# Moving the load of the second key chunk past a block's end, with two value products, an own norm and two sets of transposes reordered

## The chip, the cores and the metric

The kernel runs on the 8 NeuronCores of one Trainium2 chip. The cores hold the same program and exchange nothing; each computes the whole first layer and an eighth of the tokens of the second. The metric is the device time in microseconds of the slowest core.

On each core five engines run their own instruction streams in order and meet at semaphores: TensorE (PE, matrix products and transposes into PSUM), VectorE (DVE), ScalarE (ACT), GpSimd (POOL) and SyncE (SP), which here only issues DMA transfers. An engine that waits for a semaphore holds back everything behind it in its stream.

## The reference

Two layers over 2,048 tokens of width 128, 16 heads of width 8. Layer 0 adds causal softmax attention and a ternary feed-forward network; layer 1 adds a linear attention and, side by side with it, a block of causal softmax attention followed by a mixture of 8 experts.

```python
x = L0_attn_x
xn = _layernorm(x, axis=-1)
x = x + _L0_attn_ref(xn, ...) + _L0_ffn_ref(xn, ...)
xn = _layernorm(x, axis=-1)
x = x + _L1_attn_ref(xn, ...) + _L1_ffn_ref(xn, ...)
...
# _L1_attn_ref: linear attention; q, k rotated, then relu
vk = jnp.einsum('bhke,bhkd->bhed', v_pad, k)
num = jnp.einsum('bhed,bhld->bhle', vk, q)
attn = num[..., :-1] / (num[..., -1:] + EPS)
...
# _L1_ffn_ref: softmax attention on rmsnorm(xn), rotated q and k, then the experts
h = x + _attention(_rmsnorm(x, g1), wq, wk, wv, wo)
y = h + _moe(_rmsnorm(h, g2), w_router, wg, wu, wd)
```

## The kernel before

The 2,048 tokens are four chunks of 512, taken in the order 3, 2, 1, 0 (`ORDER`); a number n in layer 1 is a place in that order. The program is three blocks one behind the other: layer 0 (its front and `attention` with the plan `EVERY`), layer 1 (`layer1_front` and `attention` with `OWN_PLAN`), and `experts`. Between two blocks all engines meet at a barrier, and no engine starts in the next block before the last one has arrived.

In `attention` one list of events sets the order on every engine. Units (row maxima, transposes, norms, projections) go through PSUM slots: PE makes unit u, DVE uses it, both in the list's order. Scores go to ACT for the exponential, POOL clears the masked corner of a diagonal tile, PE multiplies by the values, and ACT moves the finished context out of PSUM (`move`, L1064). The plan's search makes the list; `with_extras` then puts further units behind a given number of products. Those units are `EarlyKeys`: while layer 0 still runs its last products, the first two chunks of layer 1's keys and values are made. For each of these chunks: transposes of the normed tokens (`hid`), key products (`key0`, `key1`, L1320), a value product (`val`, L1322, copied out by DVE at L1329), the sum of the two rotated halves on POOL (`add`, L1338), and a split of the fp32 keys into three bf16 parts by ACT casts and DVE subtractions (`high`, `rest`, `middle`, `lowest`, L1343 to L1351). SP then writes the parts to DRAM (`store`, L94), and loads them from there into `ks`, in the layout that the score products need (`stage`, L102). A load waits until its write has landed (`e1_stored`). In the kernel before, the second chunk's load is the last thing that SP does in the block (`early.stage_rest`), and the parts of both chunks lie in `queries_home`, whose space the next block uses again.

`layer1_front` does the remaining two key chunks (places 2 and 3), the queries of the core's own 256 tokens, and keys and values of the linear attention. Its streams are written by hand:

- DVE: the norms of chunk 3, then the own tokens' norm (`statistics(dve, 0, 3)`, `normalise(dve, 0, 3)`, and the same with 1, the second norm), whose root POOL takes in `norms.spread`. Then per unit (`UNITS = (2, None, 3)`; None is the own queries) a rotation (`rotate`, L1616 or L1619), and the two subtractions of the split (L1626, L1631). Last the rotations of the linear queries and keys (L1638 to L1652).
- PE: transposes of `hid`, a gather of the own tokens (L1449), key products (L1471), value products (L1481), the own tokens' transposes (`own_columns`, L1458), transposes of `xn` (L1442), the linear products (L1514, L1494).
- ACT: the moves of these out of PSUM and the two bf16 casts of each unit's split (`part`, L1537). POOL adds the halves (L1604) in the order of units.
- SP: the load of `own_tables` (`sooner`, into the space called `gates`), seven further loads (`later`), then for each unit the write of its parts and the load back.

When the linear keys are rotated, DVE goes on to the row maxima of the second attention (L1117).

## Time and profile before

| | us |
|---|---|
| median of 3 timed runs (664.89 to 668.04) | 666.88 |
| the profiled execution, device time | 665.13 |
| span of its slowest core (core 6; the eight: 657.6 to 663.4) | 663.4 |
| DVE busy on core 6 | 522.8 (79%) |
| PE busy on core 6 | 586.3 (88%) |
| ACT, POOL busy on core 6 | 396.8 (60%), 120.9 (18%) |

The span runs from the first to the last instruction of a core; the device time of the same execution is 1.7 us longer. Busy shares are means over a program of very different stages, so a stage is read from its own stretch. All rows below are of core 6, from the stretch 465 to 525 us, where layer 0 ends and layer 1's front runs, and two rows of the later handover to the experts.

### The profile page before, as it was taken

The numbers are of one execution on the slowest core, as the hardware profiler recorded it, in microseconds if no ns is written. First come the engines' busy times: TensorE is split into PE (matmuls) and PEld (weight loads), VectorE is DVE, ScalarE is ACT, GpSimd is POOL, SyncE is SP. The second block draws the span as 40 slices with busy tenths as digits, with TensorE's granted clock in tenths as the row PEclk, the third lists the DMA queues.
The fourth block names the chain that finished last, engine by engine and source line by source line (L and its number), as shares of the span: only waits on it lengthen the run. The fifth ranks groups of instructions, "written<-read, shape, count | busy, mean of one in ns | idle before, by whom it ended". The sixth has DMA issues, their size and how long they took to land. (4 is left out here: it accounts for less than half of the span.)

```text
span 663.4 us, 12957 instructions; the slowest of 8 cores (657.6 to 663.4 us)
## 1 busy us (share of the span) xinstructions
PE 586.3 (88%) x4978; PEld 272.1 (41%) x4978; DVE 522.8 (79%) x1070; ACT 396.8 (60%) x907; POOL 120.9 (18%) x163
## 2 busy tenths in 40 slices
PE   3788889999999999999999999979566778997598
PEld 1433443232423243332333344435354325664497
DVE  4767899999999989998999988875663789860344
ACT  2521148798886969788898868664212315745242
POOL 4683330211101010101101111234231300000000
PEclk9777899999998989998999999987777859997599
DMA  5896520000000000000003000000494700242000
GB/s 135 224 239 149 122 62 1 1 1 1 3 1 2 1 2 1 1 1 3 1 1 127 3 2 1 4 2 1 108 156 134 137 1 11 88 128 67 1 1 9
DMA packets 35541, 32.12 MB, mean 48 GB/s; under 512 B 7156, under 2 KB 33924, under 8 KB 35220
## 3 DMA queue, kind: packets, MB, share of 16 engines
q1 hardware_dynamic: 31288, 23.95, 16.1%
q10 hardware_dynamic: 4192, 7.34, 3.5%
q8 instruction: 40, 0.66, 0.4%
q14 instruction: 21, 0.17, 0.1%
HBM read 21.17 MB, written 9.96 MB: 47 GB/s over the span
## 5 line engine op out<-in xcount | busy, mean ns | idle before, releaser
L1117 DVE TENSOR_REDUCE a_part_max<-psum 128x1 f32<-128x512 f32 (+5 forms) x624 | 395.9, 697 | 30.3 <-PE psum L920 16.3
L1043 ACT ACTIVATE a_probs<-psum 128x512 f32<-128x512 f32 (+8 forms) x768 | 331.3, 529 | 114.9 <-PE psum L974 66.2
L910 PE MATMUL psum<-ks,queries 48*128 48x512 bf16 (+3 forms) x736 | 193.5, 372 | 17.5 <-DVE a_part_max L1117 13.4
L974 PE MATMUL psum<-queries,ks 50*128 50x512 bf16 (+15 forms) x896 | 175.4, 323 | 6.9 <-DMA queries<-a_max_rows 4.7
L996 PE MATMUL psum<-a_probs,values 128*9 128x512 f32 (+15 forms) x1792 | 173.3, 473 | 4.2 <-POOL a_probs L1079 3.3
L910 PEld LDWEIGHTS psum<-ks,queries 48*128 48x128 bf16 x736 | 52.3, 94 | 165.6 <-DVE a_part_max L1117 144.0
L974 PEld LDWEIGHTS psum<-queries,ks 50*128 50x128 bf16 x896 | 56.2, 95 | 73.1 <-ACT a_probs L1043 44.2
L1079 POOL TENSOR_SCALAR_AFFINE_SELECT a_probs<-a_probs 128x512 f32<-128x512 f32 x64 | 40.9, 640 | 223.1 <-ACT a_probs L1043 223.0
L996 PEld LDWEIGHTS psum<-a_probs,values 128*9 128x9 f32 x1792 | 29.4, 89 | 46.3 <-issue 27.8
L920 PE MATMUL psum<-future,rows 64*128 64x128 bf16 (+2 forms) x384 | 45.0, 219 | 0.0
L920 PEld LDWEIGHTS psum<-future,rows 64*128 64x128 bf16 x384 | 31.4, 97 | 11.9 <-issue 1.2
L1053 ACT ACTIVATE hidden<-psum 128x512 f32<-128x512 f32 x16 | 9.8, 610 | 25.1 <-PE psum L1007 25.1
L1099 POOL TENSOR_TENSOR x<-a_down_out,x 128x128 f32<-128x128 f32 x16 | 7.9, 492 | 84.4 <-ACT a_down_out L1058 84.4
L1093 POOL TENSOR_TENSOR hidden<-hidden 128x512 f32<-128x512 f32 x16 | 16.7, 1045 | 35.3 <-ACT hidden L1053 35.3
L931 PE MATMUL psum<-ident,a_ctx_rows 128*128 128x36 f32 x144 | 20.4, 289 | 2.6 <-ACT a_ctx_rows L1064 2.6
L931 PEld LDWEIGHTS psum<-ident,a_ctx_rows 128*128 128x128 f32 x144 | 19.1, 205 | 6.9 <-issue 2.6
L1007 PE MATMUL psum<-cols,fcT 128*128 128x512 f32 x32 | 21.6, 761 | 0.0
L1807 ACT ACTIVATE moe_silu<-psum 128x256 f32<-128x256 f32 x24 | 9.0, 384 | 20.3 <-PE psum L1788 14.5
L1013 PE MATMUL psum<-projT,hidden 128*128 128x128 f32 x128 | 19.8, 302 | 0.0
L980 PE MATMUL psum<-late_rows,rows 64*128 64x32 bf16 x256 | 18.8, 178 | 0.0
L1847 DVE TENSOR_TENSOR moe_hidden<-psum,moe_silu 128x256 f32<-128x256 f32 x24 | 10.0, 423 | 10.8 <-ACT moe_silu L1807 10.8
L1058 ACT COPY a_down_out<-psum 128x128 f32<-128x128 f32 x16 | 4.4, 275 | 23.4 <-PE psum L1013 23.3
(216 smaller groups left out, 508.7 us busy)
## 6 DMA issues: line engine op xcount, KB each, us to landing
ks<-parts SPq DMA_DIRECT2D x16, 384.0 KB, 7.6
parts<-a_probs SPq DMA_DIRECT2D x8, 384.0 KB, 3.4
queries<-parts SPq DMA_DIRECT2D x8, 384.0 KB, 6.1
parts<-a_probs SPq DMA_DIRECT2D x8, 256.0 KB, 3.9
queries<-in_tables ACTq DMA_DIRECT2D x1, 2048.0 KB, 7.5
gates<-in_wg ACTq DMA_DIRECT2D x1, 1536.0 KB, 8.4
ups<-in_wu ACTq DMA_DIRECT2D x1, 1536.0 KB, 9.2
parts<-a_probs SPq DMA_DIRECT2D x8, 128.0 KB, 4.2
```

The lines of the kernel that those rows point to most:

```text
L910: ins = pe.matmul(ps[:, bank + b, m * w:(m + 1) * w], qs[rows(half, False), cq, 2 * j + pr, i * P:(i + 1) * P], ks[rows(half, False), 2 * ...
L920: ins = pe.matmul(ps[:, bank + b, 0:len(prs) * w].rearrange("p (m w) -> p m w", w=w)[:, :, masked + after:], c["rows64"][these, part], hid ...
L931: ins = pe.matmul(ps[:, bank, i * HR:(i + 1) * HR], ctx_rows[:, n % 2, i * P:(i + 1) * P], heads_of_rows, start=True, stop=True)
L974: ins = pe.matmul(bank[:, m, skip:W], ks[rows(half, True), 2 * j + pr, t * P:(t + 1) * P], qs[rows(half, True), cq, 2 * j + pr, skip:W], s ...
L980: ins = pe.matmul(bank[:, :, skip:skip + masked], c["rows64"][these, part], late_rows(these, part, HB), start=False, stop=part == 1, skip_ ...
L996: ins = pe.matmul(ps[32 * g:32 * g + D + 1, O0, skip:W], values[:, t, HQ * j + g, :], probs[:, k % RING, g % 2, g // 2, skip:W], start=(t ...
L1007: ins = pe.matmul(ps[:, bank_of(b), :], fcT[:, what * P:(what + 1) * P], cols[:, n * CH:(n + 1) * CH], start=True, stop=True)
L1013: ins = pe.matmul(ps[:, bank_of(b), 0:P], relu[:, g, what * P:(what + 1) * P], projT[:, g, :], start=(g == 0), stop=(g == G - 1))
L1043: act.activation(probs[:, k % RING, half, prs[0]:prs[-1] + 1, skip:W], ps[:, bank_of(b), :].rearrange("p (h q) -> p h q", h=HB)[:, :, skip:W],
L1079: pool.affine_select(out=corner, in_=corner, compare_op=ALU.is_ge, fill=0.0, base=0, pattern=[[0, 2], [0, 2], [1, masked]], channel_multip ...
L1093: pool.tensor_tensor(relu[:, g, :], relu[:, g, :], relu[:, g, :], ALU.mult).then_inc(squared, 1)
L1117: dve.tensor_reduce(part_max[live, b, :, kc].rearrange("p (h m i) -> p h m i", h=2, m=2)[:, halves[0]:halves[-1] + 1, prs[0]:prs[-1] + 1, ...
```

## The change

Five edits, all around the end of the first block and in the front of the second:

1. The load of the second early key chunk (two DMAs, with the wait for its write) leaves the end of layer 0's block. SP issues it in layer 1's front instead, behind `own_tables` and ahead of the seven `later` loads. As the write may then still be reading while the next block runs, its source moves from `queries_home` to the space of `tern`, which is free by then.
2. The value product of the first early chunk moves from behind the eighth product after the last turn to the eleventh; that of the second from behind the ninth to behind the last norm unit (place `None`).
3. On DVE in the front the first unit's rotation moves behind the own tokens' statistics, and the own norm's last step ahead of the first subtraction. On POOL the own norm's second root stands ahead of the first addition.
4. On PE the transposes of `xn` for places 0 and 1 move from behind the last value product to behind the first, ahead of the own tokens' transposes; the wait for the `later` loads stays where it was.
5. On ACT the moves follow: both `xn` columns ahead of the first cast, the own columns behind the second cast, the last value move behind the third unit's first cast.

```diff
@@ with_extras
                 placed += [("unit", entry) for place, entry in self.extras if place == after]
+            if step == ("unit", ("norm", len(self.jobs) - 1, None)):
+                placed += [("unit", entry) for place, entry in self.extras if place is None]
@@ EVERY
-                     (8, ("key0", 1, None)), (8, ("key1", 1, None)), (8, ("val", 0, None)), (9, ("val", 1, None))])
+                     (8, ("key0", 1, None)), (8, ("key1", 1, None)), (11, ("val", 0, None)), (None, ("val", 1, None))])
@@ attention, sync
-            if early:
-                early.stage_rest(sp)
@@ layer1_front, sync
-        for items, there in ((sooner, sooner_in), (later, later_in)):
-            for dst, src in items:
-                sp.dma_start(dst, src).then_inc(there, 16)
+        for dst, src in sooner:
+            sp.dma_start(dst, src).then_inc(sooner_in, 16)
+        stage_last(sp)
+        for dst, src in later:
+            sp.dma_start(dst, src).then_inc(later_in, 16)
@@ tensor
         value_products(2)
+        pe.wait_ge(cols_moved, NC - FIRST)
+        transposes(xn, xn_ready, 0, turned_xn)
+        transposes(xn, xn_ready, 1, turned_xn)
         own_columns()
         keys(UNITS.index(None))
         keys(UNITS.index(3))
         value_products(3)
-        pe.wait_ge(cols_moved, NC - FIRST)
         pe.wait_ge(later_in, LATER)
-        transposes(xn, xn_ready, 0, turned_xn)
-        transposes(xn, xn_ready, 1, turned_xn)
@@ gpsimd
-        for step in range(norms.EARLY, 7):
+        for step in range(norms.EARLY, 8):
             norms.spread(pool, step)
         for m in range(U + 1 + NC):
-            if m == 1:
-                norms.spread(pool, 7)
@@ build
-            early_parts = queries_home[:, H // 2 * CH:H // 2 * CH + EarlyKeys.CHUNKS * 3 * CH].rearrange("p (n r q) -> p n r q", n=EarlyKeys.CHUNKS, r=3)
+            early_parts = [home[:, 0:3 * CH].rearrange("p (r q) -> p r q", r=3) for home in (
+                queries_home[:, H // 2 * CH:2 * (H // 2) * CH], tern[:].rearrange("p y g d -> p (y g d)").bitcast(BF16))]
```

SP around the end of layer 0's block, before; `parts` is the DRAM scratch of the split keys, and `gates` the space in which `own_tables` lands:

```order
L94 DMA parts<-queries 128x3x512 [waits e1_split]
L94 DMA parts<-queries 128x2x512
L94 DMA parts<-queries 128x512
L102 DMA ks<-parts 48x8x512 [waits e1_stored0]
L102 DMA ks<-parts 48x8x512
L102 DMA ks<-parts 48x8x512 [waits e1_stored1]
L102 DMA ks<-parts 48x8x512
L864 UNCONDITIONAL_BRANCH [waits a0_max_loaded1,a0_max_loaded0]
L865 UNCONDITIONAL_BRANCH [waits barrier_Pool_Activation_PE_DVE_SP_release]
L1417 DMA gates<-in_own_tables 128x4x256
L1417 DMA wl<-in_linear_weights 128x640
```

And the same place now; the two branches are the way out of the block and through the barrier:

```order
L94 DMA parts<-tern 128x3x512 [waits e1_split]
L94 DMA parts<-tern 128x2x512
L94 DMA parts<-tern 128x512
L102 DMA ks<-parts 48x8x512 [waits e1_stored0]
L102 DMA ks<-parts 48x8x512
L866 UNCONDITIONAL_BRANCH [waits a0_max_loaded1,a0_max_loaded0]
L867 UNCONDITIONAL_BRANCH [waits barrier_Pool_Activation_PE_DVE_SP_release]
L1416 DMA gates<-in_own_tables 128x4x256
L102 DMA ks<-parts 48x8x512 [waits e1_stored1]
L102 DMA ks<-parts 48x8x512
L1419 DMA wl<-in_linear_weights 128x640
```

The wait for `e1_stored1` and its two loads have moved from ahead of the barrier to behind it, with one load ahead of them.

DVE in layer 1's front, from the second norm of chunk 3 to the first unit's split, as a difference (`xn_own` and `hid_mine` are the own tokens' first and second norm; the L1616 rows are the first unit's rotation):

```order
-L1616 SCALAR_TENSOR_TENSOR queries<-psum,queries 128x512
-L1616 SCALAR_TENSOR_TENSOR gates<-psum,queries 128x512
 L1279 TENSOR_SCALAR xn_own<-x_own,n_mv,n_rstd 128x128 x2
 L1243 BN_STATS n_st<-xn_own 128x6 x2
...
 L1254 TENSOR_TENSOR n_var<-n_mv,n_square 128x2
+L1616 SCALAR_TENSOR_TENSOR queries<-psum,queries 128x512
+L1616 SCALAR_TENSOR_TENSOR gates<-psum,queries 128x512
+L1276 SCALAR_TENSOR_TENSOR hid_mine<-xn_own,n_rstd,g 128x128 x2
 L1626 TENSOR_TENSOR queries<-queries,parts 128x512
-L1276 SCALAR_TENSOR_TENSOR hid_mine<-xn_own,n_rstd,g 128x128 x2
 L1631 TENSOR_TENSOR parts<-queries,parts 128x512
```

The own norm no longer stands behind the rotation, nor its last step behind the first subtraction.

ACT in the front before, from the second move of `hid` columns on (`own_cols` the own tokens' columns, `ups` behind L1547 the `xn` columns, `parts` the casts of the three units in order, 256 wide those of the own queries):

```order
L1530 COPY ups<-psum 128x512
L1537 CAST parts<-queries 128x512
L1541 COPY values<-psum 128x64x8
L1567 COPY own_cols<-psum 128x512
L1537 CAST parts<-queries 128x512
L1537 CAST parts<-queries 128x256
L1541 COPY values<-psum 128x64x8
L1537 CAST parts<-queries 128x256
L1537 CAST parts<-queries 128x512
L1547 COPY ups<-psum 128x512 x2
L1537 CAST parts<-queries 128x512
L1551 COPY v_lin<-psum 128x4x128
```

And now:

```order
L1532 COPY ups<-psum 128x512
L1543 COPY values<-psum 128x64x8
L1549 COPY ups<-psum 128x512 x2
L1539 CAST parts<-queries 128x512 x2
L1572 COPY own_cols<-psum 128x512
L1539 CAST parts<-queries 128x256 x2
L1539 CAST parts<-queries 128x512
L1543 COPY values<-psum 128x64x8
L1539 CAST parts<-queries 128x512
L1553 COPY v_lin<-psum 128x4x128
```

The `xn` columns have gone to the front, the own columns behind both casts of the first unit, and the second value move behind the third unit's first cast.

## Rows read from the trace of the kernel before

**Rows 1.** Timeline, SP, 460 to 520 us: start, duration, line, what, times.

```profile
481.88 0.41 SPq L1417 DMA_DIRECT2D gates<-in_own_tables  x1
...
483.66 10.19 SPq L1417 DMA_DIRECT2D blocks<-in_blocks  x1
...
496.48 0.43 SPq L1417 DMA_DIRECT2D late_rows<-in_late_rows  x1
```

**Rows 2.** Timeline, SP, 480 to 560 us: second early load, query load.

```profile
480.53 0.82 SPq L102 DMA_DIRECT2D ks<-parts  x2
...
514.50 1.23 SPq L102 DMA_DIRECT2D queries<-q_parts  x2
```

**Rows 3.** Timeline, DVE, 460 to 510 us: last work of layer 0.

```profile
470.51 0.68 DVE L1329 COPY values<-psum 128x512 f32<-128x512 f32 x1
...
477.57 0.69 DVE L1173 TENSOR_TENSOR x<-psum,x 128x512 f32<-128x512 f32 x1 [2.23 <-PE psum L959]
481.92 0.87 DVE L1243 BATCH_NORM_STATS2 n_st<-x 128x6 f32<-128x128 f32 x4 [3.66 <-PEq L864]
```

**Rows 4.** Timeline, DVE, 618 to 625 us: the handover to the experts.

```profile
620.63 0.42 DVE L1173 TENSOR_TENSOR hid_own<-psum,xn_own 128x256 f32<-128x256 f32 x1 [1.38 <-PE psum L959]
621.59 0.48 DVE L1851 BATCH_NORM_STATS2 n_st<-hid_own 128x6 f32<-128x128 f32 x2 [0.53 <-PEq L864]
```

**Rows 5.** Timeline, PE, 425 to 500 us: first early value product.

```profile
465.65 1.05 PE L1322 MATMUL psum<-wf,p_flat 128*128 128x128 f32 x8
```

**Rows 6.** Timeline, ACT, 463 to 479 us: cast and move at layer 0's end.

```profile
470.17 0.62 ACT L1343 CAST queries<-p_flat 128x512 bf16<-128x512 f32 x1 [0.51 <-POOL p_flat L1338]
470.69 0.58 ACT L1064 COPY a_ctx_rows<-psum 128x512 f32<-128x512 f32 x1
```

**Rows 7.** Timeline, DVE, 460 to 510 us: norms in layer 1's front.

```profile
484.76 1.12 DVE L1279 TENSOR_SCALAR xn<-x,n_mv,n_rstd 128x128 f32<-128x128 f32 x4 [1.56 <-POOL n_rstd L1269]
...
489.16 0.49 DVE L1243 BATCH_NORM_STATS2 n_st<-x_own 128x6 f32<-128x128 f32 x2 [1.57 <-ACT x_own L1562]
...
492.50 0.69 DVE L1616 SCALAR_TENSOR_TENSOR queries<-psum,queries 128x512 f32<-128x512 f32 x1 [1.54 <-DMA gates<-in_own_tables]
...
493.70 1.54 DVE L1279 TENSOR_SCALAR xn_own<-x_own,n_mv,n_rstd 128x128 f32<-128x128 f32 x2
```

**Rows 8.** Timeline, DVE, 498 to 545 us: second and third unit, front's end.

```profile
502.52 0.42 DVE L1619 TENSOR_TENSOR queries<-psum,gates 128x256 f32<-128x256 f32 x1 [0.92 <-PE psum L1471]
...
504.55 0.43 DVE L1626 TENSOR_TENSOR queries<-queries,parts 128x256 f32<-128x256 f32 x1 [1.27 <-ACT parts L1537]
...
507.35 0.68 DVE L1616 SCALAR_TENSOR_TENSOR queries<-psum,queries 128x512 f32<-128x512 f32 x1
...
523.47 0.27 DVE L1176 MEMSET psum<- 128x256 f32 x1
```

**Rows 9.** Timeline, PE, 498 to 545 us: own columns to linear products.

```profile
498.62 0.69 PE L1458 MATMUL psum<-ident,hid_mine 128*128 128x128 f32 x2 [6.39 <-DVE hid_mine L1276]
...
500.41 2.07 PE L1471 MATMUL psum<-own_cols,wf 128*128 128x256 f32 x4 [0.68 <-ACT own_cols L1567]
...
506.76 1.10 PE L1514 MATMUL psum<-own_cols,wl 128*128 128x256 f32 x4
511.16 5.36 PE L1494 MATMUL psum<-wl,ups 128*128 128x256 f32 x16 [3.31 <-ACT ups L1547]
```

**Rows 10.** Timeline, ACT, 498 to 545 us: two moves in the front.

```profile
506.08 0.59 ACT L1541 COPY values<-psum 128x512 f32<-128x512 f32 x1 [1.57 <-PE psum L1481]
...
514.83 0.59 ACT L1551 COPY v_lin<-psum 128x512 f32<-128x512 f32 x1 [2.72 <-PE psum L1494]
```

**Rows 11.** Timeline, POOL, 428 to 500 us: first unit's addition.

```profile
493.87 1.29 POOL L1604 TENSOR_TENSOR queries<-queries,gates 128x512 f32<-128x512 f32 x1 [2.81 <-DVE gates L1616]
```

**Rows 12.** Stretches: busy of PE, PEld, DVE, ACT, POOL; granted clock; DMA; GB/s.

```profile
504.00:505.00 1.00, 1.00 (x4) 0.52 (x3) 0.43 (x1) 0.40 (x1) 0.08 (x1) 0.86 0.87 293
...
511.00:512.00 1.00, 0.84 (x2) 0.75 (x3) 0.35 (x1) 1.00 (x3) 0.00 (x0) 0.55 0.56 125
```

More of the change, by code:

```diff
@@ L1297, with __init__ @@
     CHUNKS = 2
-    def __init__(self, core, ps, norms, first_in, sooner_in, wf, tables, ident, values, cols, flat, turn, parts, parts_dram, rows_of, k_staged):
+    def __init__(self, core, ps, norms, first_in, sooner_in, wf, tables, ident, values, cols, flat, turn, parts, parts_dram, rows_of, k_staged, stored):
         self.ps, self.norms, self.first_in, self.sooner_in, self.wf, self.tables, self.ident = ps, norms, first_in, sooner_in, wf, tables, ident
@@ L1304, in __init__ @@
             core.sem(f"e1_{n}") for n in ("added", "high", "rested", "middle", "split"))
-        self.stored = [core.sem(f"e1_stored{n}") for n in range(self.CHUNKS)]
+        self.stored = stored
         self.staged = 0
@@ L1342, in part @@
         act.wait_ge(ready, n + 1)
-        act.copy(self.parts[:, n, which, :], source[:, n, :]).then_inc(made, 1)
+        act.copy(self.parts[n][:, which, :], source[:, n, :]).then_inc(made, 1)
     def subtract(self, dve, name, n):
@@ L1563, in scalar @@
         columns(3)
+        value_move(2)
+        xn_columns(0)
+        xn_columns(1)
         part(0, 0)
-        value_move(2)
+        part(0, 1)
         act.wait_ge(own_turned, 1)
         act.copy(own[:].rearrange("p y q -> p (y q)"), ps[:, 7, :]).then_inc(own_moved, 1)
-        part(0, 1)
         part(1, 0)
-        value_move(3)
         part(1, 1)
         part(2, 0)
-        xn_columns(0)
-        xn_columns(1)
+        value_move(3)
         part(2, 1)
@@ L1662, in vector @@
         dve.wait_ge(sooner_in, SOONER)
-        rotate(0)
         norms.normalise(dve, 0, 3)
         norms.statistics(dve, 1, 3)
+        rotate(0)
+        norms.normalise(dve, 1, 3)
         rest_of(0)
-        norms.normalise(dve, 1, 3)
         lowest(0)
@@ L1910, in build @@
         first_in, sooner_in = core.sem("first_in"), core.sem("sooner_in")
+        early_stored = [core.sem(f"e1_stored{n}") for n in range(EarlyKeys.CHUNKS)]
         queries_home = core.sb("queries", [P, NC * H // 2 * CH], BF16)
@@ L1961, in build @@
                       loads_after={2 * NQ - 1: load_tables},
-                      network=(cols, fcT, projT, hidden, tern, m1, uT, gate, tern_made), aside=norms.early(), roots=norms.spread, early=early,
+                      network=(cols, fcT, projT, hidden, tern, m1, uT, gate, tern_made), aside=norms.early(), roots=norms.spread, early=early_keys,
                       between={14 * (i + 1): split for i, split in enumerate(late)})
```

16 lines of the change are left out of this document (8 added, 8 removed).

## The prediction, made before the changed kernel was run

> **What bounds the kernel now.** I read the busy shares first: DVE 79%, PE 88%, neither full, so a stage must be read by itself. Then the timeline of each engine around the end of layer 0's block, and of the front behind it, looking for what each engine waits for. The reader should see three things.
>
> First, the barrier. DVE finishes layer 0 at 477.57 + 0.69 = 478.26 us, and starts the front only at 481.92, after 3.66 us [rows 3]. What came last is SP: the second early load starts at 480.53 and takes 0.82 to issue, so SP leaves at 481.35, and its first DMA of the next block is at 481.88, 0.53 later [rows 1, 2]. Where DVE itself is the last to arrive, at the experts, the next block starts 621.59 - 621.05 = 0.54 after it [rows 4]. So layer 0's block ends 3.1 us later than its arithmetic, for a load that nothing needs yet.
>
> Second, the own tokens' norm. DVE stands 1.54 us for `own_tables`, then rotates the first unit, and only then norms the own tokens [rows 7]; PE idles 6.39 us until `hid_mine` is there at 498.62 [rows 9]. The queries, the linear products and the row maxima hang on this.
>
> Third, from there on a chain goes between DVE, POOL, ACT and PE, with every engine mostly waiting: rotation of the second unit at 502.52, of the third at 507.35, linear products at 511.16, their first value move at 514.83, and the front's end at 523.47, where DVE goes into the maxima without a gap worth naming [rows 8, 9, 10]. I count the front from its start at 481.9: own columns 16.7, own key products 18.5, second rotation 20.6, third rotation 25.5, linear products 29.3.
>
> **Edit 1, the load past the barrier.** SP's last work in the block is now the first chunk's load, which follows the last write without waiting for it, so DVE's last addition is last to arrive, and the start is 0.54 behind it. The two DMAs do not vanish: 0.82 of issue on SP goes into the front, with the wait for the write. Queued behind them on SP are the seven `later` loads and the first unit's write. `own_tables` now goes out ahead of the second early load rather than behind it; it was waited for until 492.50, issued at 481.88, so it took 10.6 [rows 1, 7]. Even with the same 10.6 it lands at 10.6 in the front, when DVE asks for it at 492.50 - 1.54 - 481.9 = 9.1; with one early load fewer in the queue I take it to be there, so the 1.54 goes (bounds: nothing gained, all gained).
>
> **Edit 2, the value products.** Each costs PE 1.05 and DVE a copy of 0.68 [rows 3, 5]. Out of the way, the last scores start 1.0 earlier. The gain reaches ACT's move of the last context only through POOL: ACT stands for POOL's second addition until 470.17, casts, and moves behind it at 470.69 [rows 6]. That addition waits for POOL's last mask, which hangs on the last scores, so it comes about 1.0 earlier too. Against this, the second copy now stands on DVE between the last norm and the last flip: +0.68. Net: DVE ends 0.4 earlier (bounds: 0.7 later, if the addition does not move; 1.0 earlier, if the copy hides). The products themselves lie in PE's waits. So the front starts at 478.26 - 0.4 + 0.54 = 478.4, against 481.9: **-3.5** (-4.1 to -2.4).
>
> **Edit 3, the own norm.** Before, from its normalisation at 493.70 to `hid_mine` at 498.62 it took 4.92, with 1.54 for the two normalisations, beside POOL's addition [rows 7, 9, 11]. Four such took 1.12 where POOL was still [rows 7], so two take 0.56; I take that, as POOL has nothing but the roots there. The rotation (492.50 to 493.70, 1.2) moves to where the root on POOL was waited for, and costs little. New: 9.1 + 0.1 + 4.92 - 0.98 = 13.1 in the front, against 16.7 (bound 14.1).
>
> **Edits 4 and 5, the streams behind it.** PE's own columns are then ready, but ACT copies them only behind both casts of the first unit. Its rotation ends at about 13.1 - 0.7 = 12.4; then POOL's addition 1.29 [rows 11], a cast 0.62 [rows 6], a subtraction 0.68 as any DVE operation of 512 [rows 3], a cast 0.62, the copy 0.59 [rows 10], and hand-overs: 16.3. The own key products start there, against 18.5: **-2.2**. This is where 1.4 of edit 3's 3.6 is lost.
>
> From the second rotation to the third it was 507.35 - 502.52 = 4.83 [rows 8]. In it, ACT's value move at 506.08, which waited 1.57 for PE, stood ahead of a cast whose input was ready at 504.55 + 0.43 = 504.98 [rows 8, 10]. The move now comes later; the cast can start at 505.0 rather than about 506.5: **-1.5**, leaving 3.3.
>
> From the third rotation to the linear products it was 3.81, ended by ACT's column moves [rows 8, 9]. These moves are now done early, but the linear query products, done at 506.76 before, share their bank with the value move, which comes behind the third unit's first cast. So: 3.3 to the cast's end, 0.5 for the value move, and the query products on the path, 2.1 at the low clock or 1.1 at the high one [rows 9]: 5.9 or 4.9. The first linear products then took 514.83 - 511.16 = 3.67, the clock being 0.55 at their start, PE having idled 3.31 us [rows 9, 10, 12]; now the query products run ahead of them, so that the clock rises earlier within them: 2.5 (bounds 1.8 and 3.7). In sum 8.4 against 7.48: **+0.9**.
>
> The transposes of `xn` lie in PE's idle 6.39 us, and cost the path nothing unless the own norm overtakes them: they can end at 11.5 in the front, the norm comes at 13.1.
>
> **The TensorE clock.** Four own key products took 2.07 at 500.41, four of the same shape 1.10 at 506.76 [rows 9]: the clock was at 1.2 GHz at the first and 2.4 at the second, and rose between 504 and 505 (0.86) [rows 12]. Ahead of 500.41 PE had done only transposes since its idle stretch. In the new order `xn` transposes fill part of that stretch. I take the own key products at 2.07 as before; at 1.10 the sum would be 1.0 better.
> The Trainium skill, "TensorE: Matmul & The Clock Gate", Part 4 (PE-mode transpose), says that transposes do not count as work for releasing the full clock. By that rule, moving them forward wins nothing and the sum is -6.3; if they did count, -7.3. The rows at 498.62 and 500.41 agree with the rule, though they do not prove it.
>
> **The sum.** -3.5 - 2.2 - 1.5 + 0.9 = -6.3. The linear rotations, maxima, products and experts behind follow their inputs and shift as a whole: the front's end goes from 523.5 to 517.2. The profiled execution took 665.13, so 658.8. It lies 1.75 below the median of the runs shown, and a median is forecast: 666.88 - 6.3 = 660.6. By the bounds: start -4.1 to -2.4, front -5.2 (all clock terms) to -0.6 (slow normalisation, slow linear products, `own_tables` late): 657.5 to 663.9.
>
> **Rivals.**
> *The clock is kept up.* PE's gaps shrink at the barrier (4 us to about 1.5), in the front's middle and ahead of the query products. Own key products 2.07 to 1.10, query products the same, and the gather, for whose result DVE waits 1.57 [rows 7], could each give 1.0 to 1.5. For it: less idle PE. Against: the own products still stand behind 16.3 - 13.1 = 3 us with transposes alone. Time: -7.5 to -9, about 658.6.
> *The loads hold the linear stage.* SP sat 10.19 us in issuing `blocks`, and the last `later` load went out at 496.48 [rows 1]. They had landed by 506.76, when the products behind that wait ran [rows 9]; more the rows do not say. The new order needs them at 478.4 + 25 = 503.5. If they land no earlier than 506.8, 3.3 of the gain is lost: -3.0, 663.9. For it: the same bytes in one queue, now with a wait ahead of them. Against: the queue starts earlier, and SP was through with `blocks` at 493.85, 12 us before the products.
> *The queries come late, and it is slower.* SP's stall in `blocks` delays the first unit's write, everything behind it on SP, and last the query load, issued at 514.50 to 515.73 before [rows 2]; it must land before the first maximum. In the new order that is due at 517.2, and the load goes out at about 506. Each us past the point where it lands at 517.2 costs one; at 523.5 the whole gain is gone, and past 526.8 the kernel is slower by 0.5%. That needs SP some 13 us behind its new schedule. Against it: SP has no such amount of work, and its slack before the first write was 4 us.
> *The start does not move*, since something else than SP holds the barrier: -2.8 alone, 664.1. Against it: the 0.53 above.
>
> **Chances.** A measurement of this kernel tells about 0.5% (3.3 us) from no change. Forecast (-5 to -7.3): 0.50. Clock: 0.25. Held by loads, or another part lost (-2.5 to -5): 0.19, of which 0.07 within 0.5%. Start unmoved: 0.03, within. Slower: 0.03. That makes faster 0.87, within 0.10, slower 0.03. The range 656.8 to 663.9 leaves out the slower case, the best of the clock case and the worst of the others.
>
> **What would show it.** SP's front starts about 0.5 behind DVE's last addition, and PE's and DVE's gaps at the barrier shrink from 3.66 to below 0.7. `own_tables` is no longer what a rotation waits for. Own columns are transposed at about 13 in the front, the own key products start at 16.3, third rotation at 21.7, first linear value move at 30.1, front's end 38.8. If own key products take 1.1, the clock rival is right. If PE waits for a DMA ahead of the linear query products, the loads hold it. What would make it wrong: a DVE or POOL wait that I put beside other work (the root, the addition) coming out on the path, or a start that follows something other than DVE.

## The result, and the profile after

The changed kernel takes 663.4 us in the median against 666.8 of before (21 runs each). The ratio is 0.9941 [0.992, 0.9962], so 3.9 us less (2.5 to 5.3). Measured again on another chip the ratio was 0.9921 [0.9892, 0.9949]. The sign and the range were right, but 663.4 lies near the slow end of the range (663.9): 6.3 was forecast, and 3.9 falls into the band of 2.5 to 5 that had a chance of 0.19, not into that of the sum (5 to 7.3, chance 0.50). The profiles can say where part of the rest is. In the ratios and means here, runs in which one die was disturbed are left out, and of one profile (edits 1 and 2) the two disturbed cores.

The spans of the eight cores come first, in the profiled execution of the changed kernel:

```profile
core 0: 663.4 us, clock 0.897
core 1: 650.9 us, clock 0.924
core 2: 654.4 us, clock 0.914
core 3: 658.6 us, clock 0.909
core 4: 653.0 us, clock 0.916
core 5: 655.3 us, clock 0.922
core 6: 646.7 us, clock 0.926
core 7: 659.4 us, clock 0.907
```

They lie 16.7 apart, and the metric is the largest. The slowest core is no longer the one whose rows were read before, so stages must be compared on all eight. This one execution took 665.2, no less than the 665.1 of before's: on its slowest core, 0, layer 0 was already late ahead of everything that was edited (its last but one addition starts at 460.9 us, on before's slowest core at 455.5). Here is a typical one, core 3: DVE at the handover and in the front (start, duration, line, what, idle time before it and what ended it):

```profile
479.34 0.69 DVE L1173 TENSOR_TENSOR x<-psum,x 128x512 f32<-128x512 f32 x1 [1.31 <-PE psum L959]
480.58 0.87 DVE L1243 BATCH_NORM_STATS2 n_st<-x 128x6 f32<-128x128 f32 x4 [0.54 <-PEq L866]
...
490.29 0.60 DVE L1279 TENSOR_SCALAR xn_own<-x_own,n_mv,n_rstd 128x128 f32<-128x128 f32 x2 [0.21 <-POOL n_rstd L1269]
...
492.00 0.69 DVE L1616 SCALAR_TENSOR_TENSOR queries<-psum,queries 128x512 f32<-128x512 f32 x1
...
493.23 1.62 DVE L1276 SCALAR_TENSOR_TENSOR hid_mine<-xn_own,n_rstd,g 128x128 f32<-128x128 f32 x2
...
502.64 0.68 DVE L1616 SCALAR_TENSOR_TENSOR queries<-psum,queries 128x512 f32<-128x512 f32 x1
...
519.74 0.27 DVE L1176 MEMSET psum<- 128x256 f32 x1
```

PE on the same core, at the barrier and from the own tokens' transposes to the linear products, and ACT's first linear value move:

```profile
480.81 1.09 PE L1444 MATMUL psum<-ident,hid 128*128 128x128 f32 x4 [1.51 <-PEq L866]
...
494.90 0.44 PE L1460 MATMUL psum<-ident,hid_mine 128*128 128x128 f32 x2 [2.67 <-DVE hid_mine L1276]
...
497.26 2.07 PE L1473 MATMUL psum<-own_cols,wf 128*128 128x256 f32 x4 [1.70 <-ACT own_cols L1572]
...
506.55 1.37 PE L1516 MATMUL psum<-own_cols,wl 128*128 128x256 f32 x4 [4.00 <-ACT values L1543]
507.71 5.08 PE L1496 MATMUL psum<-wl,ups 128*128 128x256 f32 x16
...
511.10 0.59 ACT L1553 COPY v_lin<-psum 128x512 f32<-128x512 f32 x1 [3.81 <-PE psum L1496]
```

The local picture is the forecast one. The wait at the barrier is 0.54 where it was 3.66 [rows 3]; the rotation at 492.00 waits for nothing where it stood 1.54 for `own_tables` [rows 7]; counted from the front's start at 480.58, the own key products come at 16.7 (16.3 forecast), the third rotation at 22.1 (21.7), the front's end at 39.2 (38.8), against 18.5, 25.5 and 41.6 before [rows 8, 9].

To see all cores, I cut each core's DVE timeline at five rows: the start of the last but one addition of layer 0 (`x<-psum,x`), the end of the last, the first statistic of the front, the MEMSET at its end, and the first statistic of the experts. The table gives means over the eight cores of one profiled execution, in us, with the experiments below ("again" is the same kernel in another execution). The last column counts the cores on which the granted clock is at 0.5 about 39 to 43 us behind the front's end, inside the second attention. "Cores" is the mean of all cores over all runs of that kernel; beside these, before has 661.0 to 661.5 on each of four chips.

| kernel | ratio to before | cores | tail of layer 0 | handover | front | attention | low at 39 to 43 |
|---|---|---|---|---|---|---|---|
| before | | | 22.7 | 3.3 | 41.8 | 96.8 | 0 |
| before, again | 1.0013 [0.9995, 1.0032] | 661.0 | 22.7 | 3.6 | 41.4 | 96.4 | 0 |
| changed | 0.9941 [0.992, 0.9962] | 656.1 | 21.6 | 0.5 | 39.0 | 96.6 | 1 |
| changed, again | 0.9921 [0.9892, 0.9949] | 657.0 | 22.4 | 0.5 | 39.0 | 98.0 | 5 |
| edit 1 | 0.9945 [0.9923, 0.9968] | 657.4 | 22.7 | 0.5 | 41.1 | 96.6 | 0 |
| edit 2 | 0.9986 [0.9969, 1.0002] | 660.0 | 22.6 | 2.5 | 42.2 | 96.1 | 0 |
| edits 3 to 5 | 0.999 [0.997, 1.0011] | 660.7 | 22.7 | 3.4 | 40.3 | 98.2 | 5 |
| edits 1, 2 (profile: six cores) | 0.9906 [0.9874, 0.9937] | 657.0 | 22.1 | 0.5 | 41.2 | 96.5 | 0 |
| value move early | 0.9892 [0.9855, 0.9928] | 654.6 | 22.1 | 0.5 | 36.2 | 99.8 | 5 |
| products as filler | 0.9911 [0.9876, 0.9946] | 655.8 | 22.5 | 0.5 | 38.8 | 97.5 | 4 |
| transposes as filler | one execution | | 22.2 | 0.5 | 38.4 | 97.7 | 4 |
| attention filled | 0.9896 [0.9835, 0.9958] | 656.1 | 22.4 | 0.5 | 38.8 | 97.5 | 0 |
| three steps | 0.987 [0.9816, 0.9925] | 654.2 | 22.2 | 0.5 | 35.9 | 97.8 | 1 |
| three steps and filler | 0.9882 [0.9852, 0.9912] | 652.3 | 22.2 | 0.5 | 36.1 | 97.3 | 1 |

Over the two profiles of each kernel the change is -0.7 in the tail, -2.9 at the handover, -2.6 in the front, and +0.6 in the attention behind it, in which nothing was edited. The first three were forecast at -0.4, -3.1 and -2.8; the fourth at nothing. So in the mean of the cores the attention is where the forecast and the profiles part.

What happens in those 39 to 43 us is seen by comparing two cores of one execution, the changed kernel run again. The stretches begin 35, 39 and 43 us behind each core's front end (core 1: 515.7, core 6: 517.1). Columns: busy of PE, PEld, DVE, ACT, POOL; granted clock; DMA share; GB/s. Core 6:

```profile
552.00:556.00 4.00, 3.02 (x77) 1.72 (x77) 3.46 (x5) 1.00 (x5) 0.00 (x0) 1.00 0.12 16
556.00:560.00 4.00, 3.66 (x52) 2.32 (x50) 3.58 (x4) 3.84 (x9) 0.00 (x0) 1.00 0.97 339
560.00:564.00 4.00, 4.00 (x76) 2.35 (x73) 3.92 (x4) 2.47 (x7) 0.00 (x0) 1.00 0.14 48
```

Core 1:

```profile
551.00:555.00 4.00, 3.12 (x80) 1.60 (x78) 3.46 (x5) 1.56 (x8) 0.00 (x0) 1.00 0.02 5
555.00:559.00 4.00, 3.39 (x40) 2.31 (x42) 3.53 (x4) 2.77 (x6) 0.00 (x0) 0.77 0.96 295
559.00:563.00 4.00, 4.00 (x61) 1.79 (x55) 2.74 (x3) 1.92 (x5) 0.00 (x0) 0.81 0.29 102
```

Both do the same instructions with the same lull of PE in the first stretch (3.0 and 3.1 of 4 us busy). On core 1 the clock then falls and PE becomes the bound: in the third stretch DVE is busy 2.7 instead of 3.9. The five cores that show this take 99.0 for the attention, the other three 96.2.

The lull itself is no news: before has it too (PE busy 2.9 of 4 us on core 6, 35.5 us behind its front's end), with the clock at 1.00. What differs is the clock ahead of it. On both cores the granted clock is 0.5 for 23.9 us from shortly behind the front's end. Core 6 has it back at 25.1 us behind the front's end, core 1 at 27.8. Here is a stretch of 1 us on each, about 26 us behind the front's end, core 6 first:

```profile
543.00:544.00 1.00, 1.00 (x22) 0.48 (x15) 0.87 (x2) 0.38 (x1) 0.00 (x0) 1.00 0.00 0
542.00:543.00 1.00, 1.00 (x14) 0.13 (x4) 0.38 (x1) 0.04 (x1) 0.00 (x0) 0.50 0.00 0
```

And PE behind its longest wait in the lull, on core 6 37.8 us behind the front's end, on core 1 39.0:

```profile
554.92 0.39 PE L910 MATMUL psum<-ks,queries 48*128 48x512 bf16 x2 [0.72 <-DVE a_part_max L1117]
554.71 0.39 PE L910 MATMUL psum<-ks,queries 48*128 48x512 bf16 x2 [0.73 <-DVE a_part_max L1117]
```

So core 1 has lost 1.2 us of its 2.6 ahead of the lull, and the rest behind it. When the clock comes back tells the cores apart in all kernels of the table whose attention is unchanged: on 62 profiled cores it came back within 26.3 us of the front's end, and none shows the low stretch; on 26 it came back at 26.8 to 28.3, and 24 of these show it. All 40 cores with the front in its old order are among the 62. Why the new order brings the clock back later on some cores is not shown.

The tail of layer 0 splits the same way. PE on core 6, from its wait for ACT's context move to the last output product:

```profile
470.89 1.05 PE L931 MATMUL psum<-ident,a_ctx_rows 128*128 128x36 f32 x8 [1.32 <-ACT a_ctx_rows L1064]
471.77 1.14 PE L1322 MATMUL psum<-wf,p_flat 128*128 128x128 f32 x8
...
475.56 1.13 PE L959 MATMUL psum<-wo,a_ctx_cols 128*128 128x128 f32 x8 [2.21 <-DVE a_ctx_cols L1153]
```

And on core 1:

```profile
468.20 1.73 PE L931 MATMUL psum<-ident,a_ctx_rows 128*128 128x36 f32 x8 [1.32 <-ACT a_ctx_rows L1064]
469.74 2.05 PE L1322 MATMUL psum<-wf,p_flat 128*128 128x128 f32 x8
...
473.55 2.05 PE L959 MATMUL psum<-wo,a_ctx_cols 128*128 128x128 f32 x8 [0.90 <-DVE a_ctx_cols L1153]
```

The same wait of 1.32, and behind it every product at half the pace on one core and at full pace on the other. Four of the eight cores end the tail in 21.5 to 21.7, four in 23.1 to 23.2; before, all sixteen took 22.7. The four that lose the clock here are among the five that lose it in the attention.

### The profile page after: what moved, and what is told of

The parts are those of the page before. It is cut to its first block and busy times, and to the rows that moved or that the text cites. A ratio compares the mean times of both kernels' runs of the same rounds, so it can differ in the third digit from the quotient of the medians.

```text
span 663.4 us, 12958 instructions; the slowest of 8 cores (646.7 to 663.4 us)
## 1 busy us (share of the span) xinstructions
PE 593.8 (90%) x4978; PEld 275.4 (42%) x4978; DVE 524.2 (79%) x1070; ACT 398.4 (60%) x907; POOL 120.8 (18%) x163
## 5 line engine op out<-in xcount | busy, mean ns | idle before, releaser
L910 PE MATMUL psum<-ks,queries 48*128 48x512 bf16 (+3 forms) x736 | 195.6, 378 | 18.7 <-DVE a_part_max L1117 13.8
L996 PE MATMUL psum<-a_probs,values 128*9 128x512 f32 (+15 forms) x1792 | 176.1, 481 | 4.5 <-POOL a_probs L1079 3.8
L920 PE MATMUL psum<-future,rows 64*128 64x128 bf16 (+2 forms) x384 | 46.6, 227 | 0.0
L920 PEld LDWEIGHTS psum<-future,rows 64*128 64x128 bf16 x384 | 32.4, 100 | 13.1 <-issue 3.6
L1053 ACT ACTIVATE hidden<-psum 128x512 f32<-128x512 f32 x16 | 9.8, 613 | 24.8 <-PE psum L1007 24.8
L1093 POOL TENSOR_TENSOR hidden<-hidden 128x512 f32<-128x512 f32 x16 | 16.7, 1043 | 34.4 <-ACT hidden L1053 34.4
L1013 PE MATMUL psum<-projT,hidden 128*128 128x128 f32 x128 | 22.5, 329 | 0.0
L1013 PEld LDWEIGHTS psum<-projT,hidden 128*128 128x128 f32 x128 | 19.1, 229 | 4.9 <-issue 3.2
```

The lines of the kernel that those rows point to most:

```text
L910: ins = pe.matmul(ps[:, bank + b, m * w:(m + 1) * w], qs[rows(half, False), cq, 2 * j + pr, i * P:(i + 1) * P], ks[rows(half, False), 2 * ...
L920: ins = pe.matmul(ps[:, bank + b, 0:len(prs) * w].rearrange("p (m w) -> p m w", w=w)[:, :, masked + after:], c["rows64"][these, part], hid ...
L996: ins = pe.matmul(ps[32 * g:32 * g + D + 1, O0, skip:W], values[:, t, HQ * j + g, :], probs[:, k % RING, g % 2, g // 2, skip:W], start=(t ...
L1013: ins = pe.matmul(ps[:, bank_of(b), 0:P], relu[:, g, what * P:(what + 1) * P], projT[:, g, :], start=(g == 0), stop=(g == G - 1))
L1093: pool.tensor_tensor(relu[:, g, :], relu[:, g, :], relu[:, g, :], ALU.mult).then_inc(squared, 1)
```

## The experiments

**The kernel before, again.** No edit.

> The kernel before, unchanged, to see how far its eight cores lie apart. In the profiled run of the changed kernel the cores' spans reach from 646.7 to 663.4 us, in that of before from 657.6 to 663.4; the changed kernel's layer 0 ended between 469.8 and 482.7 us although its code is the same there but for the last products. Theory A: each core gains the forecast 6 to 7 us, but a core's layer 0 varies by several us from run to run with the granted clock, in both kernels, and the slowest of eight sets the time; then the eight spans of this kernel lie some 10 us or more apart in most runs, as those of the changed kernel do. Theory B: the change itself makes the cores vary; then they lie about 6 us apart here. Time by both: 666.8, ratio 1.00.

Ratio 1.0013; the spans of its cores lie 9.3 us apart in the mean of 12 runs (7.2 to 13.8). So cores differ widely in both kernels, and the 5.8 of the first profile was chance; theory B, that the cores differ by the change alone, falls. In its profile the last but one addition of layer 0 comes between 451 and 460 us on the eight cores.

**Edit 1 alone.**

```diff
-            if early:
-                early.stage_rest(sp)
...
+        stage_last(sp)
```

> Edit 1 alone: the second early load goes behind the barrier, and the second chunk's parts into the space of tern; everything else as before. My theory: DVE's last addition comes last to the barrier, the front starts 0.54 behind it instead of 3.66, the wait for own_tables goes or shrinks from 1.54: front's end 3.1 to 4.6 earlier against DVE's last addition, mean of the cores 3 to 4.5 lower, time about 663. If the change makes the cores vary (theory B) and does so by the space of tern, their spans lie some 13 us apart here and the slowest gains only 1 to 2: about 665. If the barrier is held by something else: 666.8.

0.9945, by the slowest core as large as the whole change; in the mean of the cores 3.7 less (657.4 against 661.1), where the whole change has 5.0. Handover 0.54 on every core; the front 0.5 shorter.

**Edit 2 alone.**

```diff
-(8, ("val", 0, None)), (9, ("val", 1, None))
+(11, ("val", 0, None)), (None, ("val", 1, None))
```

> Edit 2 alone: the two value products behind the later products and the last norm. My theory: alone it is worth nothing, since SP's second early load holds the barrier whatever DVE does, and that load hangs on the split of the second chunk, not on the value products; DVE may end 0.4 to 1.2 earlier and then waits that much longer: 666.8, ratio 1.00. Rival: the products in their old place delay the second chunk's split too, then the load and the start come 1 earlier: 665.8.

By the slowest core 0.9986, not to be told from nothing. But the mean of the cores is 660.0 against 661.1 of before on that chip, each uncertain by about 0.2: 1.1 less, and the median 665.6 is close to the 665.8 of the rival. SP still holds the barrier (the handover is 1.3 to 4.1), but it issues the second early load earlier, 23.7 us behind the start of the last but one addition instead of 24.8 (means of 8 and of 16 cores), and the first chunk's write 14.8 behind it instead of 16.3. So the front starts 1.1 earlier. Three cores end the tail in 21.5 to 21.6, five in 23.2 (before 22.7): the products behind the wait run at either clock.

**Edits 3 to 5 alone.** The order in the front, as in the diff of the change.

> Edits 3 to 5 alone, the order in the front, with the load ahead of the barrier as before. My theory: own_tables still lands late, and now the own norm stands behind that wait as well, so the own columns come about as far from the start as forecast plus up to 1.5 (13.1 to 14.6 in the front against 16.7), the own key products at 16.3 to 17.8, the front's end 1.3 to 2.8 earlier in the front: 664 to 665.5. By the theory that the linear stage is held by the later loads: 666.8.

0.999. Five cores have a front of 39.1 to 39.9 instead of 41.6, and exactly these five show the low clock in the attention, which takes 98.5 to 100.3. The other three keep a front of 40.7 to 42.3 and the full clock there. PE of one of the five, core 6, in two stretches of 2 us behind the lull, 41 and 43 us behind its front's end:

```profile
562.00:564.00 2.00, 1.93 (x19) 1.38 (x18) 1.53 (x3) 1.65 (x4) 0.00 (x0) 0.58 1.04 359
564.00:566.00 2.00, 2.00 (x23) 0.82 (x22) 1.08 (x1) 1.23 (x3) 0.00 (x0) 0.57 0.81 303
```

So on these cores the front wins 2 and the attention loses 2. The later loads hold nothing: on all eight cores PE's wait ahead of the linear query products ends with ACT's value move.

**The changed kernel, again.** No edit.

> The changed kernel, unchanged, beside the others on one chip. From the stretch of each core's profile (last layer 0 additions, handover, front, attention, experts) it is 6.7 us shorter than before behind the last but one addition of layer 0, but its cores' mean span over 19 runs was 656.1 against 661.1 for 43 runs of before: 5.0 less, and the slowest core's 3.8 less. Theory A: the 1.8 between is layer 0 ahead of the change, whose length follows the granted clock, so that chance of the runs or of the chip explains it; beside before on this chip the mean is then 6 to 7 lower and the time 661. Theory B: the changed kernel's layer 0 is later by itself and its cores spread wider (11.0 against 8.6): mean 5 lower again, time 663.4.

0.9921, mean of the cores 657.0 against 661.3 of before on that chip: 4.3 less. The spread was 9.2 (before's on that chip 9.9). Neither theory as it stood: layer 0 ahead of the tail is not later (454.1 against 453.8 and 454.9 in the profiles of before), but tail and attention split into two kinds of cores, which theory A did not have.

**Edits 1 and 2, the front in the old order.**

> Edits 1 and 2 without the new order in the front. Theory A: the start gains 2.9 at the barrier and the tail of layer 0 1.2 (edit 2 is worth something only once SP no longer holds the barrier), own_tables 0.6: mean of the cores 4.7 lower than before, 656.3; the front stays at 41.1 where the whole change has 39.1. Theory B (edits 1 and 2 together make layer 0 vary more): spread of the cores 11, layer 0's last but one addition 1 to 2 later in the mean, and the mean only 3 lower.

0.9906 and 657.0, the same as the whole change on that chip (0.9921, 657.0). The front stays at 41.2 as expected, so edits 3 to 5 are worth nothing measurable on top: in these profiles their 2.2 is mostly paid back by an attention of 98.0 instead of 96.5. The two means are uncertain by 0.6 and 0.3.

**The last value move early.**

```diff
         part(1, 1)
+        value_move(3)
         part(2, 0)
-        value_move(3)
```

> The changed kernel with the last value move of the front (part of edit 5) not behind the third unit's first cast but ahead of it, behind the second unit's second cast. In the changed kernel PE stood 4.00 for that move ahead of the linear query products at 506.55 on core 3, though the value products were done at 502.5. My theory: the move then runs at 502.5, the query products start at 503.1, the first linear products at about 504.5, held by the third rotation's end 503.9, instead of 507.7; the front's end comes 2.5 to 3.0 earlier (39.1 to 36.3), as DVE still has 508.0 to 508.8 for the linear query rotations: time 660.5. Rival: the first linear products fall into a stretch of low clock, or the later loads come in between, and less than 1 is won: 663.

The front is 36.2, forecast 36.3. PE on core 4 stands 0.77 for that move, where core 3 of the changed kernel stood 4.00:

```profile
500.19 1.10 PE L1516 MATMUL psum<-own_cols,wl 128*128 128x256 f32 x4 [0.77 <-ACT values L1543]
501.13 3.62 PE L1496 MATMUL psum<-wl,ups 128*128 128x256 f32 x16
```

So the changed kernel's place for the move costs 2.8 of front. Of these the attention takes 1.8 back in this profile (99.8 against 98.0): on five cores the clock stays low for 3.4 to 6.8 us behind the lull. The cores' mean is 2.4 lower than the changed kernel's on that chip (654.6 against 657.0); the ratios, 0.9892 and 0.9921, overlap in their intervals. Here it is on core 4, 40 and 44 us behind its front's end:

```profile
552.00:556.00 4.00, 3.46 (x40) 2.43 (x42) 3.50 (x4) 2.83 (x6) 0.00 (x0) 0.68 0.76 240
556.00:560.00 4.00, 4.00 (x38) 1.56 (x34) 2.47 (x3) 1.97 (x5) 0.00 (x0) 0.50 0.42 157
```

**Useless products in the front's idle time.**

```diff
+        filler(2)    # 128x512 products into a bank nobody reads
         own_columns()
+        filler(1)
         keys(UNITS.index(None))
```

> The changed kernel with three useless matrix products of 128x512 on PE, whose results nobody reads: two in its idle time ahead of the own columns, one ahead of the own key products. If the low clock at the own key products (2.07 for four of 256) comes from transposes not counting as work, products in the same place raise it: own key products 1.1 to 1.4, the next key products 1.9 instead of 2.5, second rotation 0.7 to 1.0 earlier, front's end 0.7 to 1.5 earlier. If the clock has other reasons (it comes too late for 3 us of work), they stay at 2.07 and the front at 39.1, or the fillers delay the own columns and it is 0.5 longer.

**The same with transposes** (sixteen and eight of 128x128).

> As the kernel with three useless products in the front (own key products 1.13 instead of 2.07 on 7 of 8 cores), but with transposes of the same time instead: sixteen of 128x128 ahead of the own columns, eight ahead of the own key products. If transposes do not count as work, own key products stay at 2.07. If only the waiting time counts, 1.1 to 1.4 as with the products.

PE on core 3 of each, the own key products and the next key products. With products:

```profile
494.25 1.13 PE L1473 MATMUL psum<-own_cols,wf 128*128 128x256 f32 x4 [0.84 <-ACT own_cols L1578]
495.21 1.88 PE L1473 MATMUL psum<-ups,wf 128*128 128x512 f32 x4
```

With transposes:

```profile
490.85 1.13 PE L1473 MATMUL psum<-own_cols,wf 128*128 128x256 f32 x4 [0.83 <-ACT own_cols L1578]
491.82 1.88 PE L1473 MATMUL psum<-ups,wf 128*128 128x512 f32 x4
```

1.13 instead of 2.07, on seven of eight cores with products and on all eight with transposes. The front is only 0.2 and 0.6 shorter in the mean, where 0.7 to 1.5 was expected: the linear query products still stood 4.6 for the late value move, and then mostly ran at the low clock (2.04).

**The lull in the attention filled.**

```diff
+                    for again in range(2 if tag == "a1" and u in (28, 29, 30) else 1):
                         for m, pr in enumerate(prs):
```

> The changed kernel with three score products of layer 1's attention (units 28 to 30, two matmuls of 512 each) issued twice into the same bank, 1.3 us more of PE work in a stretch, 35 to 39 us behind the front's end, in which PE waits several times for 0.2 to 0.7. In the changed kernel 6 of 16 profiled cores show the granted clock at 0.5 for 3.4 us behind that stretch, and their attention takes 98 to 100 where the others take 96.2. Theory C (the gain of the front is lost where that lull, at its new time, makes the granted clock fall): with the lull filled no core shows the low stretch at 39 to 43 us behind the front's end, the attention takes 96.5 to 97 on all cores, mean of the cores 0.5 to 1.5 lower. Theory D (the low stretch has another cause, or comes by chance whatever PE does): it stays on about 2 in 5 cores, and the attention is 0.5 longer on all.

No core shows the low stretch at 39 to 43 us any more; it showed on 5 of 8 and on 1 of 8 without the filling. So it hangs on the lull. The filling makes it rare but does not rule it out: the two kernels below keep it, and each still shows the low stretch on one core. The four cores whose tail had lost the clock still take 98.0 to 98.3 for the attention. On them the clock again comes back late (at 27.7 instead of 25.1) and the lull's longest wait ends 1.2 later than on the other four. Behind PE's next long wait, of about 3 to 4 us, the clock falls on every core of every kernel here, before included, but on these four it stays low for 10.2 us, on the other four for 6.8. Core 4, whose front ends at 517.7:

```profile
555.00:559.00 4.00, 3.32 (x43) 1.68 (x39) 3.39 (x3) 1.80 (x6) 0.00 (x0) 1.00 0.33 65
...
591.00:595.00 4.00, 0.62 (x9) 0.51 (x10) 0.68 (x3) 0.00 (x0) 0.00 (x0) 0.77 0.86 235
595.00:599.00 4.00, 4.00 (x34) 2.85 (x30) 1.31 (x5) 2.50 (x5) 0.00 (x0) 0.50 0.00 1
```

For comparison core 6 of before, 78.5 us behind its front's end:

```profile
602.00:606.00 4.00, 4.00 (x40) 2.53 (x38) 1.31 (x5) 2.14 (x5) 0.00 (x0) 0.50 0.00 0
```

Theory C is right that the low stretch hangs on the lull and wrong on the gain (mean 656.1; the changed kernel 656.1 and 657.0): part of what these cores lose is lost ahead of the lull, and part of what is kept at one wait is lost at the next.

**Three steps together.**

```diff
+(11, ("val", 0, None)), (11, ("val", 1, None))
...
+        value_move(3)   # ahead of part(2, 0), and units 28 to 30 twice
```

> Three steps on the changed kernel: the last value move ahead of the third unit's first cast (front 36.2 instead of 39.0 when tried alone, but attention 98 to 102 instead of 96 to 98); both value products behind the eleventh product, so that the second one fills PE's wait of 1.32 for the last context move; and the three score products issued twice. By theory C: no low clock behind that wait, layer 0's tail 21.5 on all cores instead of 21.5 or 23.1; no low clock in the attention behind the lull, 96.5 to 97.5; mean of the cores 4 lower than the changed kernel's 656.5, 652 to 653, time 658. By theory D: tail and attention as mixed as before, mean 654 to 655, time 661.

0.987 [0.9816, 0.9925]: faster than before and, by the cores' mean (654.2 against 656.1 and 657.0), than the changed kernel; before has 661.5 on this chip, and 661.1 and 661.3 on two others. The tail is 22.2 on all eight cores: with a value product in the wait for the context move, cores no longer differ there, but not at the 21.5 that I expected. Attention 96.4 to 98.9, so theory C's 96.5 to 97.5 is missed, and with it the mean of 652 to 653; the median is 658.9.

**And the transposes as filler with it.**

> The kernel of three steps (last value move early, both value products behind the eleventh product, three score products twice; its front 36.3, attention 96.4 to 98.9, cores' mean 654.2) with the useless transposes in PE's idle time of the front added, which brought the own key products from 2.07 to 1.13 and the next key products from 2.4 or 3.6 to 1.88 when tried on the changed kernel. There the front won only 0 to 0.9, as its linear products waited for the late value move and ran at the low clock. With the move early, the second rotation should come 0.95 earlier and the third with it, the linear products at 22.5 instead of 23.2 to 25.2: front 35.3 to 35.6, cores' mean 653.2, time 658. Rival: what the front wins the attention gives back, by low clock in other places: front 35.4, attention 1 longer in the mean, time 658.9 as without.

Median 658.3, ratio 0.9882: against 0.987 no difference that these runs can tell, though the cores' mean is the lowest of all (652.3; 654.2 without, each uncertain by 0.4 to 0.7). On seven of eight cores the linear query products now come early enough to meet another wait, of 0.96 to 1.94; PE on core 3, whose front began at 476.2:

```profile
498.29 1.55 PE L1523 MATMUL psum<-own_cols,wl 128*128 128x256 f32 x4 [1.94 <-DMA late_rows<-in_late_rows]
```

## Why the prediction was right, and where it was not

**The start, -3.5.** Right. Handover 3.45 to 0.54 in the mean of the cores (-2.9), and -3.1 by the rows of core 6. PE's gap at the barrier was to fall below 0.7 as well and is 1.51 (4.54 before), since PE also stands while DVE makes its last addition. DVE's end was put 0.4 earlier, with 0.7 later to 1.0 earlier as bounds: it is 1.2 earlier where the clock holds, 0.5 later where it falls, 0.7 earlier in the mean. The mechanism given (POOL's addition comes earlier) misses that the tail's last products now run at one clock or the other: before, the last output product took 2.05 after a wait of 1.45 on the core of the rows; now 1.13 or 2.05.

**`own_tables`.** No longer waited for, with SP's stall in `blocks` as before.

**The own norm.** The two normalisations took 0.60 (0.56 taken). The last step of `hid_mine` was left at 0.61 and took 1.62: it stands beside POOL's first addition. On core 3 this is:

```profile
493.37 1.33 POOL L1604 TENSOR_TENSOR queries<-queries,gates 128x512 f32<-128x512 f32 x1 [0.17 <-DVE gates L1616]
```

The step ends 0.15 behind that addition: of its two instructions the first took 0.35, the second 1.35. The prediction had named a wait beside the addition as a sign of being wrong. The Trainium skill, "SBUF — State Buffer", Who interferes with whom, says that a DVE instruction with two SBUF inputs contends with a GpSimd instruction that reads SBUF, and calls the contention an exclusive lock; these rows agree. The own columns are so 1.2 late (14.3, not 13.1), yet the own key products only 0.4, since ACT's copy stood behind the second cast, as the sum had it.

**Front, -2.8.** Right: second to third rotation 3.26 (3.3 forecast), first linear value move at 30.5 (30.1), front -2.6 in the mean. From the third rotation to that move it took 8.46 (511.10 - 502.64) where 8.4 was forecast, on core 3 by luck: the query products held the path for 1.16, not 2.1, and the first linear products for 3.39, not 2.5. The +0.9 for the late value move was a true cost, and a larger one than I priced: in its other place 2.8 is won.

**"The linear rotations, maxima, products and experts behind follow their inputs and shift as a whole."** This is the step that failed. The front's gain reaches the maxima, but the attention behind it is a stage in which PE is nearly the bound. On 6 of 16 profiled cores it took 98.4 to 100.0 against 96.6 in the mean of before (two of whose 16 cores took 98 as well, without the low stretch). On these six the clock came back later ahead of the lull, and fell again behind it, where it had not fallen on any of 16 before. Edits 3 to 5 alone show it with nothing else changed: front -2, attention +2 on the same five cores, ratio 0.999. In the mean of the 16 cores this step costs 0.6 of the 2.4 us between the forecast and the measured time; for the rest see what stays open. Most of the measured gain is so edit 1's: each alone, edit 1 lowers the cores' mean by 3.7, edit 2 by 1.1, edits 3 to 5 by 0.4, the whole change by 5.0 and, on the other chip, 4.3.

**The TensorE clock.** The own key products were taken at 2.07 and took 2.07. The reason given was not right. The Trainium skill, "TensorE: Matmul & The Clock Gate", Part 4 (PE-mode transpose), says that transposes in PE's transpose mode do not count as work for the full clock; here sixteen and eight of this kernel's fp32 transposes, put into the idle time, raised it as products did (1.13 on eight of eight cores). For these transposes the measurement decides; whether they run in the mode that the page means, their records do not show. What kept the clock low was the idle time of 2.7 and 1.7 us. The rival that the clock is kept up did not come true here; with the idle time filled, it had its 1.0 per product group right and its effect on the end wrong, as what was won there waited behind the value move.

**The range.** The bounds give 657.5 to 663.9, and the range begins at 656.8 with nothing worked out for it; that end had no part in the outcome.

**The loads** did not hold the linear stage, which needed them at 26 us in the front. Their limit is seen in the last experiment: 21 to 22 us, on core 3 22.1 (498.29 - 476.2).

**What stays open.** The stages sum to -5.6, the cores' mean over all runs fell by 5.0 and 4.3 (the first against 661.1 for before in the runs that came next), the slowest core's time by 3.9 and 5.3. From tail to attention, the ten profiled cores that keep the clock in both places gain 6.9 in the mean (164.4 to 157.5), the four that lose it in both 3.1 (to 161.3), and the metric takes the slowest of eight; that this is the whole of the difference was not shown. Layer 0 ahead of the tail, the same code in both kernels, varies by 5 to 12 us between the cores of one profile, so that eight cores fix its mean only to about 1. Why the clock comes back later on some cores with the new front is open too.

## What to carry to other kernels

Taking a transfer off a barrier was a gain that the work behind it did not take back (3.4 in the stages, 3.7 in the cores' mean); shortening a stage by reordering pays only as far as the next stage keeps its own pace, so the stage behind the edit needs its row too. Where PE is nearly the bound and has waits of a microsecond or less, look at the granted clock on all eight cores, not on one: a moved wait that costs nothing in itself can halve the pace of what follows on some of them. When the metric is the slowest of several cores, cut every core's timeline at the same rows before judging a stage.

## What the runs showed of the hardware

- The same program on the same chip in the same execution keeps the full granted clock behind a wait of 1.32 us on some cores and falls to 0.5 on others; core 1 then took 2.05 for a product group that takes core 6 1.14. The Trainium skill, "TensorE: Matmul & The Clock Gate", Part 1 (the HAM clock gate), says that the gate's watch runs freely and does not start with the kernel, so that the point of a change varies from run to run; that it differs between the cores of one execution here agrees with that.
- A lull in which PE never waits longer than 0.73 us was followed by the low clock on 24 of 48 cores with the front in its new order, and on none of 40 with the old one. Work put into the lull left it on 2 of 24 cores. Most of the loss stayed all the same: attention 98.2 on the four cores of the filled kernel whose clock came back late, 99.0 on the five with the low stretch at 39 to 43 without the filling, 96.2 on the other three of that execution.
- PE's useless work did not lengthen the front in the mean (38.8 and 38.4, against 39.0), and brought the next product groups from 2.07 to 1.13 and from 3.2 to 3.6 or 2.5 to 1.88.
